# Gate times skip formed early in a recurrent layer with a gated FFN, and four weight chunks cast a second time

### What does this kernel compute?

```python
xn = _layernorm(x, axis=-1)
# recurrent branch, P = 1024 complex states
Lambda = exp(-exp(nu_log) + 1j * exp(theta_log)); gamma = exp(gamma_log)
Bu = einsum('ph,blh->blp', (B_re + 1j * B_im) * gamma[:, None], xn)
xs_t = Lambda * xs_{t-1} + Bu_t                 # associative_scan over the sequence
s = einsum('hp,blp->blh', C_re + 1j * C_im, xs).real + D * xn
# feed-forward branch, 1024 -> 4096 -> 1024
g = silu(relu(xn @ W1 + b1) @ W2 + b2)
out = x + s * g
```

### What was edited?

In the first pass VectorE forms x + gate * skip in the piece's own tile before C's product is there (`gated_skip_pair`), and afterwards out = that + gate * product (`output_pair`, two operations in place of three and the next piece's skip). Pieces 6 and 7 get tiles of their own in the second half of `pq`, so skips alternate between two tiles. The last step does the same (`step_end_last`). The chunks B 2, W1 5, B 3 and W1 7 are no longer stored in the first pass; in the third step GpSimd casts them from f32 again, and their bf16 copies are stored then. Three last chunks instead of four are cast ahead from DRAM to DRAM. TensorE takes the second step's transposes later, interleaved with its first products; the casts start after the first quarter of x; VectorE does one level of its tables after the statistics of the second step; and in the third step the first sums of h stand before the last `state`.

```diff
@@ -47,6 +47,20 @@
 SLOTS = 6
 GATE_SLOT = 6
 
+LATE = [("B", 2), ("W1", 5), ("B", 3), ("W1", 7)]
+
+
+def is_cast(n):
+    return n < NCH or (STEPS[n][0] == K0 and STEPS[n][1:] in LATE)
+
+
+def is_kept(n):
+    k, kind, i = STEPS[n]
+    if (kind, i) in LATE:
+        return k == K0
+    return n < N_COPY
+
+
 SLOT, BEFORE = [], []
 _free, _last = [0, 1, 2, GATE_SLOT], {}
 for _n in range(N_ALL):
@@ -54,7 +68,7 @@
         _free.remove(GATE_SLOT)
         _free.append(3)
     if _n == NCH:
-        _free[3:3] = [4, 5]
+        _free[2:2] = [4, 5]
     _s = _free.pop(0)
     _free.append(_s)
     SLOT.append(_s)
...
+PRE_FROM = NCH - 3
+
+
+PRE_BEFORE = [sum(SLOT[m] == SLOT[n] for m in range(PRE_FROM, min(NCH, n + 1)))
+              for n in range(N_ALL)]
...
@@ -298,10 +316,12 @@
 
     def piece_tile(j):
 
-        if j in (4, 5):
+        if j < 4:
+            return vxf[:, j * 512:(j + 1) * 512]
+        if j < 6:
             return yy[:, (j - 4) * 512:(j - 3) * 512]
         if j < 8:
-            return vxf[:, (j % 6) * 512:(j % 6 + 1) * 512]
+            return pq[:, (j - 4) * 512:(j - 3) * 512]
         return xt[1][:, (j - 8) * 512:(j - 7) * 512]
 
     def halves(ap):
...
@@ -384,15 +404,18 @@
         keep_sums(21)
         load(24)
         load(25)
-        keep_sums(22)
         load(26)
         load(27)
+        keep_sums(22)
         load(28)
         keep_sums(23)
         for n in range(NCH + 5, N_ALL):
             k, kind, i = STEPS[n]
             c = n - INDEX[(k, "B", 0)]
-            load(n)
+            if not is_cast(n):
+                load(n)
+            if k == K0 and c >= 3 and is_kept(n - 3):
+                keep(n - 3)
             if c == 6 and k > K0:
                 eng.wait_ge(v_out, 8 * (k - 1) + 6)
                 eng.dma_start(out_rows(k - 1, 0), xt_half(k - 1, 0)).then_inc(d_out[0], 16)
...
@@ -464,19 +488,23 @@
         eng.wait_ge(p_id, 1)
         eng.affine_select(pq[:, 128:256], pq[:, 0:128], [[1, 128]], ALU.is_equal, 0.0,
                           base=0, channel_multiplier=-1).then_inc(p_id, 1)
-        eng.wait_ge(d_x0[1], 16)
+        eng.wait_ge(d_x0[0], 16)
         for n in range(NCH):
+            cast(n)
             if n == 3:
-                eng.wait_ge(d_x1[TB - 1], 16)
-            cast(n)
-            if n in (4, 6, 8, 10):
-                pre_cast(PRE_FROM + n // 2 - 2)
+                pre_cast(PRE_FROM)
+                pre_cast(PRE_FROM + 1)
+            if n == 6:
+                pre_cast(PRE_FROM + 2)
             if n == 8:
                 for dst, src in ((d_rep, dv_d), (b2_rep, b2_d)):
                     eng.dma_start(dst[:, :], bass.AP(src.ap().tensor, 0, [[0, 128], [1, H]])
                                   ).then_inc(d_rows, 16)
...
@@ -519,20 +547,20 @@
                                   ident[:, :], start=True, stop=True)
             inst.then_inc(t_xT, 1)
 
-        def bu_first():
-
+        def bu_first(s):
+
+            for c in range(4):
+                transposes(s, c)
             w = chunk(0, "B", 0)
-            for c in range(4):
-                transposes(0, c)
             for kc in range(CH):
-                eng.wait_ge(a_xT, kc + 1)
+                eng.wait_ge(a_xT, 8 * s + kc + 1)
                 for comp in range(2):
                     inst = eng.matmul(bk(comp), w[:, comp * 1024 + kc * 128:
                                                   comp * 1024 + kc * 128 + 128],
-                                      xT[:, kc * N:(kc + 1) * N],
+                                      xT_of[s][:, kc * N:(kc + 1) * N],
                                       start=(kc == 0), stop=(kc == CH - 1))
                 if kc + 4 < CH:
-                    transposes(0, kc + 4)
+                    transposes(s, kc + 4)
             inst.then_inc(t_bu, 1)
 
...
                 for ml in range(4):
                     w1_pair(0, i, ml)
-            bu_one(0, 2)
+            bu_pair(1, 0)
             eng.wait_ge(a_norm, 2 * TB)
-            for c in range(4):
-                transposes(1, c)
-            bu_one(0, 3)
-            for c in range(4, CH):
-                transposes(1, c)
-            eng.wait_ge(a_xT, 16)
-            bu_pair(0, 1)
+            eng.wait_ge(a_vv, 3)
+            bu_first(1)
...
@@ -842,6 +866,12 @@
             return gg[:, (2 * b + q) * 512:(2 * b + q + 1) * 512]
         return bass.AP(h1f, (8 * (1 - b) + 4 * q) * 256, [[8192, 128], [256, 4], [1, 128]])
 
+    def skip_tile(k, j):
+
+        if k == NSTEP - 1 and j >= 4:
+            return vxf[:, (j - 4) * 512:(j - 3) * 512]
...
@@ -932,10 +962,8 @@
 
             if j < 4:
                 eng.wait_ge(v_u, 16)
-            elif j < 6:
+            elif j < 8:
                 eng.wait_ge(v_xs, 16)
-            elif j < 8:
-                eng.wait_ge(d_op[j - 6], 16)
             else:
                 eng.wait_ge(t_w2, 16)
...
@@ -951,10 +979,10 @@
             p = 8 * ((j % 8) // 4) + j % 4
             if j == 0:
                 eng.wait_ge(v_xs, 16)
-            if j >= 4:
-                eng.wait_ge(v_out, j - 3)
+            if j >= 2:
+                eng.wait_ge(v_pre, j - 1)
             eng.wait_ge(d_xp[j % 8], 16 * (j // 8 + 1))
-            eng.activation(pq[:, (j % 4) * 512:(j % 4 + 1) * 512], piece_tile(j), AF.Identity,
+            eng.activation(pq[:, (j % 2) * 512:(j % 2 + 1) * 512], piece_tile(j), AF.Identity,
                            scale=lnf[:, p:p + 1], bias=lnf[:, p + 4:p + 5]).then_inc(a_d, 1)
...
@@ -989,21 +1015,19 @@
                     evict_pair_vv(p)
                 for p in range(16 * i, 16 * i + 16):
                     evict_pair_h1(p)
-            for j in range(6):
+            for j in range(8):
                 load_piece(j)
-            for j in range(4):
+            skip_pair(0)
+            skip_pair(1)
+            for j in range(0, 6, 2):
+                gate_pair(j)
+                gate_pair(j + 1)
+                skip_pair(2 + j // 2)
+            gate_pair(6)
+            gate_pair(7)
+            for j in range(5, 8):
                 skip_pair(j)
             for j in range(8):
-                gate_pair(j)
-            for j in range(2):
-                store_piece(j)
-                skip_pair(4 + j)
-            for j in range(2):
-                load_piece(6 + j)
-            for j in range(2, 4):
-                store_piece(j)
-                skip_pair(4 + j)
-            for j in range(4, 8):
                 store_piece(j)
             ln_root(K0)
...
@@ -1051,7 +1073,7 @@
                 copy(P0[q], P1[q])
             for j in range(2):
                 silu_fast(k, j)
-            for j in range(4):
+            for j in range(4 if k + 1 < NSTEP else 8):
                 skip_norm(k, j)
...
-        def combine_pair(j):
+        def gated_skip_pair(j):
+
             x = piece_tile(j)
-            d = pq[:, (j % 4) * 512:(j % 4 + 1) * 512]
-            eng.wait_ge(t_c, j + 1)
-            t = mark(eng.tensor_tensor(d, d, bk(j % 8), ALU.add), v_c)
-            eng.wait_ge(*t)
+            d = pq[:, (j % 2) * 512:(j % 2 + 1) * 512]
             eng.wait_ge(a_g, j + 1)
             t = mark(eng.tensor_tensor(d, d, gate_tile(j), ALU.mult))
             eng.wait_ge(*t)
-            t = mark(eng.tensor_tensor(x, x, d, ALU.add), v_out)
+            t = mark(eng.tensor_tensor(x, x, d, ALU.add), v_pre)
+            eng.wait_ge(*t)
+
+        def output_pair(j):
+
+            x, g = piece_tile(j), gate_tile(j)
+            eng.wait_ge(t_c, j + 1)
+            t = mark(eng.tensor_tensor(g, g, bk(j % 8), ALU.mult), v_c)
+            eng.wait_ge(*t)
+            t = mark(eng.tensor_tensor(x, x, g, ALU.add), v_out)
             eng.wait_ge(*t)
...
+
+        def last_gated_skip(j):
+
+            x, d = last_x(j), skip_tile(NSTEP - 1, j)
+            eng.wait_ge(a_g, 8 * (NSTEP - 1) + j + 1)
+            t = mark(eng.tensor_tensor(quarters(d), quarters(d), gate_view(j), ALU.mult))
+            eng.wait_ge(*t)
+            t = mark(eng.tensor_tensor(x, x, d, ALU.add))
+            eng.wait_ge(*t)
+
+        def last_output(j):
+
+            b, h, q = OUTS[j]
+            kk = NSTEP - 1 - K0
+            x, d, g = last_x(j), skip_tile(NSTEP - 1, j), gate_view(j)
+            eng.wait_ge(t_c, 8 * (NSTEP - 1) + j + 1)
+            if (b, h) == (1, 1):
+                eng.wait_ge(a_cp, 12 * kk + 10 + q + 1)
+                eng.wait_ge(a_m5, 2 * kk + q + 1)
+                t = mark(eng.tensor_tensor(quarters(d), quarters(bk(OUT_BANK[j])), m5_view(q),
+                                           ALU.add), v_c)
+                eng.wait_ge(*t)
+                t = mark(eng.tensor_tensor(quarters(d), quarters(d), g, ALU.mult))
+            else:
+                t = mark(eng.tensor_tensor(quarters(d), quarters(bk(OUT_BANK[j])), g, ALU.mult),
+                         v_c)
+            eng.wait_ge(*t)
+            t = mark(eng.tensor_tensor(x, x, d, ALU.add), v_out)
+            eng.wait_ge(*t)
```

(238 more changed lines are left out.)

### Where does the old version spend its time?

How to read it: one execution, slowest core, us unless ns; L and a number is a source line. 1 busy time by engine, 2 the same in 40 slices (tenths; PEclk the granted TensorE clock), 3 DMA queues, 4 the chain that set the end, 5 groups by cost and what they waited for, 6 DMA issues and landing times.

```text
span 2642.6 us, 37787 instructions; the slowest of 8 cores (2626.1 to 2642.6 us)
## 1 busy us (share of the span) xinstructions
PE 2556.3 (97%) x12128; PEld 1169.2 (44%) x12128; DVE 2123.7 (80%) x2921; ACT 958.8 (36%) x1345; POOL 28.6 (1%) x52
## 2 busy tenths in 40 slices
PE   5989799999999999999999999999999999999997
PEld 2434344444444444444444444444444444444443
DVE  7996357969789696988969799796978969698795
ACT  4332113243342434333243333434334343433422
POOL 0100000000000000000000000000000000000000
PEclk8999999999999999999999999999999999999999
DMA  7899968686876859678686877868687685967755
GB/s 192 110 178 217 192 173 265 219 271 223 276 250 224 276 200 299 223 254 263 210 276 212 289 237 241 264 210 289 216 272 261 212 277 197 303 223 253 250 192 197
DMA packets 115216, 620.10 MB, mean 235 GB/s; under 512 B 10064, under 2 KB 16208, under 8 KB 51792
## 3 DMA queue, kind: packets, MB, share of 16 engines
q1 hardware_dynamic: 101360, 578.88, 67.1%
q0 software_dynamic: 7136, 32.51, 7.9%
q10 hardware_dynamic: 6528, 6.29, 0.9%
HBM read 577.79 MB, written 69.21 MB: 245 GB/s over the span
## 4 chain that ended last, share of the span: by engine, by line
PE 85%; DVE 6%; DMA 5%; issue 2%; ACT 1%; ACTq 0%; DVEq 0%; SPq 0%; POOLq 0%
PE PS L552 28%; PE PS L689 25%; PE PS L543 15%; PE PS L756 12%; DMA ring<-w 3%; PE PS L622 3%; PE PS L517 1%; DMA xt<-x 1%; PE PS L643 1%; DMA wb<-ring 1%; DMA out<-vx 0%; DMA vx<-x 0%; DVE yy L1280 0%; DVE pq L1271 0%; DVE pq L1291 0%
## 5 line engine op out<-in xcount | busy, mean ns | idle before, releaser
L552 PE MATMUL PS<-xT,ring 128*128 128x512 bf16 x3776 | 825.4, 379 | 2.3 <-DVE pq L1326 1.7
L689 PE MATMUL PS<-ring,h 128*128 128x512 bf16 x2688 | 584.7, 379 | 0.0
L552 PEld LDWEIGHTS PS<-xT,ring 128*128 128x128 bf16 x3776 | 369.2, 98 | 448.7 <-issue 4.2
L905 ACT ACTIVATE h<-PS,par_s 128x512 bf16<-128x512 f32 x448 | 307.8, 687 | 440.9 <-PE PS L552 440.9
L543 PE MATMUL PS<-xT,ring 128*128 128x512 bf16 x1872 | 415.3, 380 | 3.6 <-DMA ring<-w 2.2
L689 PEld LDWEIGHTS PS<-ring,h 128*128 128x128 bf16 x2688 | 263.0, 98 | 317.1
L1280 DVE TENSOR_TENSOR_SCAN yy<-ab,carry,pq 128x512 f32<-128x512 f32 x256 | 313.9, 1267 | 0.0
L543 PEld LDWEIGHTS PS<-xT,ring 128*128 128x128 bf16 x1872 | 183.4, 98 | 225.8 <-issue 6.3
L896 ACT ACTIVATE vx<-PS,ab 128x1024 bf16<-128x1024 f32 x112 | 124.7, 1113 | 309.6 <-PE PS L543 309.6
L1025 ACT ACTIVATE PS<-PS 128x512 f32<-128x512 f32 x168 | 97.7, 582 | 228.5 <-PE PS L689 176.1
L1271 DVE TENSOR_TENSOR pq<-vx,cS 128x1024 f32<-128x1024 bf16 x128 | 156.8, 1225 | 22.5 <-DVE xsi L1298 18.9
(11 more groups left out here) (150 smaller groups left out, 2181.7 us busy)
## 6 DMA issues: line engine op xcount, KB each, us to landing
ring<-wt SPq DMA_DIRECT2D x294, 1024.0 KB, 6.4
ring<-wb SPq DMA_DIRECT2D x168, 1024.0 KB, 7.0
xt<-x SPq DMA_DIRECT2D x14, 2048.0 KB, 14.1
out<-xt SPq DMA_DIRECT2D x26, 1024.0 KB, 11.4
ring<-w POOLq DMA_DIRECT2D x17, 1024.0 KB, 23.0
wt<-ring SPq DMA_DIRECT2D x12, 1024.0 KB, 10.6
wb<-ring SPq DMA_DIRECT2D x9, 1024.0 KB, 14.6
wt<-ring SPq DMA_DIRECT2D x8, 768.0 KB, 14.9
```

Source lines behind the costliest of these rows:

```text
L552: inst = eng.matmul(bk(4 + p % 4), w[:, o:o + 128], right[:, kc * N:(kc + 1) * N], start=(kc == 0), stop=(kc == CH - 1))
L689: inst = eng.matmul(bk(bank), left(8 * half + jl, q), columns(w, jl), start=(start and half == 0 and jl == 0), stop=(half == 1 and jl == 7 ...
L905: eng.activation(h1[:, mi * N:(mi + 1) * N], bk(4 + mi % 4), AF.Relu, bias=b1[:, mi:mi + 1]).then_inc(a_h1, 1)
```

### How long did it take before?

| what | number |
|---|---|
| time, median of 3 | 2641.8 us |
| the profiled execution's own time | 2643.6 us |
| its span on the slowest core | 2642.6 us |
| TensorE matmul busy (PE) | 2556.3 us, 97% |
| VectorE busy (DVE) | 2123.7 us, 80% |
| PE busy in 0 to 30 and 30 to 60 us | 9.42 and 20.82 us |
| PE busy, granted clock, DMA share in 150 to 180 us | 29.11 us, 0.94, 1.03 |
| PE busy, granted clock, DMA share in 300 to 330 us | 14.69 us, 0.80, 1.02 |
| the same in 330 to 360 us | 28.39 us, 0.86, 0.56 |
| the same in 450 to 480, 480 to 510, 510 to 540 us | 30.00, 30.00, 25.25 us; 1.00, 1.00, 0.94; 0.93, 0.47, 0.72 |
| VectorE busy in 240 to 270 and 270 to 300 us | 10.50 and 12.89 us |
| PE's waits for the transposes of the second sequence step (L517 and L543 for ACT ring) | 4.2 and 2.7 us |
| a chunk cast by GpSimd's queue (ring<-w), issue to landing, median | 23.0 us |
| software queue q0, share of the 16 DMA engines | 7.9% of the span, 32.51 MB |

### What was predicted before the run?

TensorE, busy 97% of the span, was taken as the bound. Gains of 14 + 2 + 10 + 4.5 + 7 = 37.5 us, less 4.5 us for new DMA waits, took 2641.8 us to about 2609 us, range 2599 to 2621.

### Faster or slower?

The edit hardly moved the run time (-0.41%).

The changed kernel takes 2632.35 us (median of 9 runs) where the kernel before takes 2641.8 us; the ratio is 0.9959, 95% interval 0.994 to 0.9978. It is faster by 0.4%, about 11 us of the 33 that were forecast, and outside the forecast range of 2599 to 2621 us.

What follows compares the result with a forecast made beforehand.

Steps and rivals of the forecast that it cites:

- the recasts would stay mostly hidden: Third step and last W2 casts: new DMA waits mostly hidden by loading about six chunks ahead; 4.5 us taken off.
- an earlier start, later transposes and four stores spared: First pass, before W2's products: shorter waits for casts (6.4 and 5.4 us) and transposes (6.9 us); 10 us gained.
- removing the wait for a PSUM bank: Middle of the first pass: 16.9 us wait mostly removed, some 14 us, plus 2 us for the clock.
- The sums moved ahead in the third step: Third step: sums moved ahead remove most of a 4.9 us TensorE wait; 4.5 us gained.
- The tail: After the last matmuls: a third of the last outputs' work done before; about 7 us gained.

### Why was the prediction wrong?

The direction was right, and the size was wrong: 2609 us forecast, 2632.35 measured, 11 us gained in place of 33. The main cause is the second casts of four weight chunks in the third step (the recasts). With the four chunks stored in the first pass and not cast again, and everything else of the change kept, the kernel took 2615.75 and 2617.18 us, ratio 0.9903 to the kernel before, against 0.9959 with the casts: they cost 14.8 us, where 4.5 had been taken off for them and for late casts of W2 together, and bought nothing that is seen. A second step missed by 13 us: in the products of W2 and C 16 us were forecast and 2.7 came. Without the recasts the kernel was inside the forecast range, at some 26 us gained where the gains had been added up to 37.5.

- **That the recasts would stay mostly hidden, since the ring of weight slots is loaded six chunks ahead.** This step failed. The lead of the ring was counted for the recast chunks themselves, and TensorE did not wait for these. What suffered was another transfer: the store of the last C chunk's sums, which has to land before a W1 chunk can be loaded into that slot. It took 27.9 us with three recasts in flight, 4.1 us in the kernel before, and the load came 14.6 us late. TensorE then also ran its next 32 products in 9.69 us in place of 7.07. The third step took 172.6 us (median of the cores), 166.1 before the change, and 159.7 with the recasts taken out. With the recasts kept and only held until that store had landed, it took 160.6 us, and the kernel's ratio was 0.9923: their place in time is the cause of 9.5 of the 14.8 us. Whether the other 5.3 are a cost of the casts or noise is open.
- **Why casts and a store of different queues collide.** Between 420 and 447 us the software queue with the casts held 70.5% of the 16 DMA engines for 2.95 MB written, 6.5 us per MB against 3.2 in the hardware queue; a cast reads twice what it writes. The Trainium skill, page "DMA: Bandwidth & Descriptors", section "Issuing engines are not separate DMA queues", says that DMAs started by ScalarE, SyncE or GpSimd all end on the same 16 engines and interleave there. The trace agrees: the store was SyncE's, the recasts GpSimd's, and the store took 27.9 us beside them, 6.8 us in the same place without them.
- **That an earlier start, later transposes and four stores spared would give 10 us in the first pass.** The stretch up to the first product of W2 gained 6.9 us. The stores spared were worth nothing that can be seen: with all four back the third step's first product came at 400.7 us (median), without them at 403.0. Nor did the later transposes shorten their waits on the slowest core, 4.2 and 2.7 us before and 6.9 after. What went are the waits for casts of 6.4 and 5.4 us; the first matmul came at 19.0 us in place of 20.3 (median of the cores, 18.2 to 24.5 and 18.7 to 21.2). Which of the edits did this was not run by itself. Against it TensorE met a new wait of 12.9 us: ScalarE, in order, stood 13.5 us before an eviction whose tile VectorE's scan had not freed, with the evictions of h behind it. With ScalarE's order changed this wait went.
- **That removing the wait for a PSUM bank would give 16 us.** This step failed too. The wait did vanish, by the early x + gate * skip and the pieces' own tiles. It was 16.9 us on the slowest core and 6.5 to 18.4 on the eight, median 14.8. But the stretch from the first W2 product to the third step became only 2.7 us shorter (188.4 to 185.6), on the slowest core of each execution 6.4. Two new waits stand there: 3.9 us for VectorE's outputs ahead of the third step's transposes, and 7.1 us for the last W2 chunk, with a granted clock of 0.83 from 330 to 360 us. That chunk goes into the slot of a C chunk. TensorE is done with the C chunk at 300.4 us; VectorE, busy with eight outputs until 307.3, forms its sums only then; a store of 18.2 us and a load of 18.5 us follow. The chain that ended last shows it:

```profile
306.56 0.70 DVE pq L1363
...
309.88 0.70 DVE ring L1378
310.65 18.21 DMA wt<-ring
330.23 18.50 DMA ring<-pre
348.86 16.74 PE PS L646 x64
```

- **The test of that limit.** When ScalarE's order was changed so that the 12.9 us wait went, W2 began 13.2 us sooner (217.4 to 204.2, median of the cores), but the third step only 2.8 us sooner (403.0 to 400.2), and on the slowest core 2.5 us later, with new waits of 8.1 and 5.3 us for casts; the time did not fall (ratio 0.9966 against 0.9959). These casts, too, are issued only when a store has left their slot, as GpSimd's row in the changed kernel shows. So most of what TensorE gains before W2 is taken back by the transfers of W2 and C. The rule that the prediction missed: a removed wait was priced by its own length, not by the distance to the next limit.

```profile
308.07 0.53 POOL L467 DMA_DIRECT2D ring<-w  x1 [14.75 <-DMA wt<-ring]
```

- **The sums moved ahead in the third step, 4.5 us.** The wait of 4.9 us is gone, as forecast, but this edit was not run alone. With the recasts out, the third step fell from 166.1 to 159.7 us, 6.4 us; what part of it is this edit's is not shown.
- **The tail, 7 us.** Right: with the last step put back alone the kernel was 8.2 us slower (ratio 0.999), and its stretch from the fourth step to the end 6.6 us longer. VectorE ends 4.1 us after the last matmul with the early form and 12.4 us without; 1.7 us of it is paid back by a wait for ScalarE's copies, ahead of which the eight normalizations now stand.

What stays open is how the 12.9 us wait and the transfers of W2 and C would share the time if both were relieved; only the first was tried, and with the recasts in place. Whether the C chunk's sums, put ahead of the eight outputs, would bring the last W2 chunk in time was not tried either. Nor was the early form in the first pass run alone, so its 2.7 us is read from the two traces and not from a run of its own.

### What carries over to other kernels?

When a transfer is moved to another stage, look at every other transfer in that stage that something waits for: the moved one may arrive in time and still make another one late. A DMA that casts f32 to bf16 held the engines here twice as long per MB written as a plain one (6.5 us against 3.2), so it is best placed where no slot's release hangs on a store. And before the length of a wait is booked as gain, find what would be waited for next, with the distance to it; here a wait of 14.8 us (median of the cores) was worth 2.7.

### What did the runs show that was not expected?

- A store of 1 MB took 4.1 us on otherwise idle engines and 27.9 us beside three casts and a load, though the stretch wrote only 188 GB/s; without the casts the same stretch wrote 279 GB/s:

```profile
420.00:447.00 27.00, 18.91 (x87) 8.22 (x85) 25.75 (x33) 7.58 (x10) 1.07 (x2) 0.93 0.95 188
```

```profile
420.00:447.00 27.00, 27.00 (x127) 12.21 (x126) 25.75 (x32) 9.78 (x13) 0.00 (x0) 1.00 0.88 279
```

The columns are the window, its length, the busy time of TensorE, its weight load, VectorE, ScalarE and GpSimd, the granted clock, the DMA share and GB/s; the first row is the changed kernel, the second the one without recasts. The engines were busy 0.95 and 0.88 of the time. The GB/s count what is written: with the 2.95 MB of casts counted as read, in f32, the first stretch comes to (5.06 + 2.95) / 27 us = 297 GB/s. So beside casts the view's GB/s understate what the engines carry.
- The long idle stretches of TensorE cost more than themselves. After the wait of 12.9 us, 32 products took 10.02 us in place of 7.07, and the granted clock of the window from 90 to 120 us was 0.77. After those of 7.1 and 14.6 us they took 9.82 and 9.69.
